# Four edits to a fused tower kernel: front angles reordered, A scalings handed from GpSimd to VectorE, a key panel split moved behind the token loop, one rotary product moved to VectorE

## The chip, the cores and the metric

One Trainium2 chip, 8 cores, each with four of the 32 images. The cores exchange nothing: every core builds all the weights that it needs and stores its own tokens. The metric is the device time of the slowest core in microseconds (us). Engines are named TensorE (PE in the rows, PEld for its weight loads), VectorE (DVE), ScalarE (ACT), GpSimd (POOL) and SyncE (SP), which here only issues DMAs.

## What is computed

The reference has three layers, for 32 images of 128 tokens and a class token, 1024 wide:

```python
# tokens: a diagonal state-space kernel, 64 modes, 128 channels h, 1024 positions l
Wc = W * (exp(dtL) - 1) * reciprocal((exp(dtL * 1024) - 1) * Lam)      # complex
K = einsum('chn,hnl->chl', Wc, exp(dtL[..., None] * arange(1024))).real
h = concat([cls_tok, K])                                              # 129 tokens
# attention: 32 query heads, 8 key heads of 32, rotary, causal; with 129 tokens the
# first 128 keys and the last 128 keys are always allowed, so no chunk is dropped
h = h + attention(layernorm(h), wq, wk, wv, wo)
# a linear layer whose weights are a sum of four sign matrices
h = h + layernorm(h) @ (sum_k alphas[k] * bases[k]).T
```

exp(dtL * l) is a magnitude times a cosine and a sine. The kernel splits l = d + 8c + 64a, with d, c, a from tables D (8 values), C (8) and A (16), so that each is a product of three such factors.

## The kernel before

The program is `prelude` (tokens, from line 102) and `transformer` (the rest). Each engine has its own instruction list; semaphores alone order them. A `link` on VectorE is a semaphore between two of its own instructions.

**Front.** VectorE computes the arguments `a`, then (lines 565 to 572) splits the row weights `alpha` into three bf16 parts, waiting for `alpha_loaded`, and says `parts_ready`. Then come `turns` (line 574), the angles D (579 to 581, `d_phase`), the angles y (585 to 588), the rounding of A's angles (590), and C's (593 to 600, `c_phase`), then the coefficients U. GpSimd first waits for `parts_ready` and makes the first `pick` (line 368), which TensorE needs for the products of the weights (`weights(n)`, line 699, eight chunks of 96 matmuls); then it makes A's angles (374), waits for `c_phase` (381), and scales C and D with the magnitudes (387, 390). ScalarE makes the magnitudes (437), copies the weight chunks out of PSUM (447), and takes the sines; `copy_weights(0)` and `copy_weights(1)` stand ahead of the sines of y.

**Token loop.** 16 steps (`STEPS`) of 8 channels. For step i VectorE makes U1*A1 (681), C1*D1 (682) and, when GpSimd's product is there, the sum G (685). GpSimd makes C2*D2 (416) and U2*A2 (417). Three buffers deep (`DEEP`): GpSimd's step i waits for TensorE's step i - 3. TensorE multiplies (719), ScalarE evicts (493), SyncE stores to `x_tok` (337) through three buffers. A1 and A2 are multiplied with their magnitudes in quarters, the first before the loop, the others ahead of steps 1, 4 and 7 (`A_QUARTERS`): A2 on GpSimd (394), A1 on VectorE (654). Into the loop are woven the last two weight chunks, the layer norm and transposes of the first two quarters of the rows (738, 487, 663: turned on TensorE, high part on ScalarE, low part on VectorE, `low_parts`), and the split of the value panel and the key panel of the attention weights into a high and a low part: highs on ScalarE (533), the low part of the key panel on VectorE ahead of step 9 (668, `key_low`), that of the value panel on GpSimd behind the loop (422), after `key_low`. TensorE's turn of the second quarter waits for nothing of these, its turn of the last one for the low parts of the second (`need(pe, low_ready, ...)`).

**Transformer.** One list of steps, `SEQ`, is written by hand, and every engine walks it and takes its own part. The first items are `ck` (class key, which waits for `key_low`), the key product in two halves (`kp`), and the transposes of the last two quarters (`x`, line 1345), whose layer norm statistics (1177) wait for rows read back from `x_tok`. Queries: TensorE multiplies (1311), VectorE writes query times cosine (1204) and a shuffled copy `rs` (1205), GpSimd multiplies `rs` with the sine (1091) and adds (1094, semaphore `roped`). The last query block, ("q", 7), stands in the fill of (2, 1), just ahead of `("sums", 8)`, three GpSimd adds of an output panel (1069), and of the low part of panel 8 on VectorE (1230); the scores of unit 3 (1405) wait for it. Then VectorE masks (1253), takes minima (1257), adds outputs to `x` (1296) and makes the low part of the attended rows (1241).

Of the kernel before, what the change touches and what calls it, by code (L numbers as in the profile page):

```python
# [101 lines left out]
def prelude(nc, mem, io, block, scope):  # L102
# [16 lines left out]
    SECOND_LOW_AFTER = 9  # L119
# [4 lines left out]
    with ExitStack() as ctx:  # L124
# [157 lines left out]
        def outer(v, n):  # L282
            e0, ne = E0[n], NEXP[n]
            return (v.unsqueeze(2).broadcast_to([P, H, ne]),
                    eshift[:, e0:e0 + ne].unsqueeze(1).broadcast_to([P, H, ne]))
# [63 lines left out]
        def _(pool):  # L349
# [20 lines left out]

            pool.wait_ge(parts_ready, 1)
            make_pick(range(0, 2))
            pool.wait_ge(turns_ready, 1)
            G_.tensor_tensor(grid(A2, NA), *outer(turns[:], "A"), ALU.mult).then_inc(a_phase, 1)

# [32 lines left out]
            for i in range(STEPS):  # L408
                norm_parts(i)
                if i in A_QUARTERS:  # L410
                    scale_a2(A_QUARTERS[i])

# [14 lines left out]
        def _(act):  # L427
# [31 lines left out]
            copy_weights(1)  # L459
# [3 lines left out]
            nc.scalar.activation(half2, two(sin_y[:, 2 * H:4 * H]), ACT.Square).then_inc(half2_ready, 1)  # L463
            act.wait_ge(d_phase, 1)
# [73 lines left out]
        def _(dve):  # L538
# [26 lines left out]
            dve.wait_ge(alpha_loaded, 32)  # L565
            V.tensor_copy(deltab[:], delta[:])
            for k in range(NPARTS):
                last = V.tensor_copy(alpha_part[:, :, k], alpha[k][:])
                if k + 1 < NPARTS:
                    link(last)  # L570
                    link(V.tensor_tensor(alpha[k + 1][:], alpha[k][:], alpha_part[:, :, k], ALU.subtract))
            last.then_inc(parts_ready, 1)
# [9 lines left out]

            dve.wait_ge(z_ready, 1)
# [81 lines left out]
            for i in range(STEPS):  # L665
                if i == SECOND_LOW_AFTER:
                    dve.wait_ge(mem["split_high"], 1)
                    V.tensor_tensor(mem["w1"][:, 1].rearrange("p i n -> p (i n)"), mem["stage"][1][:],
                                    mem["w1"][:, 0].rearrange("p i n -> p (i n)").bitcast(F32),
                                    ALU.subtract).then_inc(key_low, 1)  # L670
# [14 lines left out]
                V.tensor_tensor(G[u], pG[:], G2[u], ALU.add).then_inc(g_ready, 1)  # L685
            low_parts(1)
# [182 lines left out]
def transformer(nc, mem, io, block):  # L869
# [12 lines left out]
    ROPES = {step: i for i, step in enumerate(s for s in SEQ if s[0] in ("k", "q"))}  # L882
    HIGHS = {step: i for i, step in enumerate(s for s in SEQ if s[0] in ("x", "al", "y"))}

    with ExitStack() as ctx:
# [144 lines left out]
        def _(pool):  # L1030
# [6 lines left out]
            for step in SEQ:  # L1037
# [45 lines left out]
                elif kind in ("k", "q"):  # L1083
# [426 lines left out]
```

## Time and profile before

| | before |
|---|---|
| median of 3 runs | 321.69 us (320.96 to 322.05) |
| the profiled execution | 321.24 us |
| span of its slowest core (core 7; core 6 the same) | 319.4 us |
| spans of the eight cores | 316.4 to 319.4 us |
| TensorE, matmuls busy | 265.2 us (83%) |
| VectorE busy | 209.9 us (66%) |
| ScalarE busy | 163.9 us (51%) |
| GpSimd busy | 158.3 us (50%) |
| chain that ended last | TensorE 59%, GpSimd 17%, VectorE 9%, issue 5%, DMA 5%, ScalarE 4% |

The profile is one execution, taken on the slowest core. Busy shares are averages over stages with different limits: up to some 90 us the tokens are made, and TensorE is busy in part only; behind that it is busy nearly always. In the rows, a line gives the start in us from the span's start, the duration, the engine, the line of the kernel, the operation with what it writes and reads, a count where several are merged, and in brackets how long the engine was idle before and what ended that. "issue" is time in which an engine waited for nothing that the profile shows.

### The profile page before, as it was taken

What the parts mean: (1) busy time and instruction counts of PE and PEld (TensorE: products, weight loads), DVE (VectorE), ACT (ScalarE), POOL (GpSimd) and SP (SyncE); (2) the same over time, 40 slices, a digit from 0 to 9 for tenths busy, and PEclk for the clock granted to TensorE, in tenths of its full rate; (3) what the DMA queues carried; (4) which work ended last, traced back from release to release, by engine and by line L of the source; (5) the groups of instructions that cost most, each with busy time, mean ns of one, the idle gap of its engine ahead of it and who ended that gap; (6) DMA issues with size and microseconds to landing.
All of it is one profiled execution on the core that took longest, in us unless ns stands there. A gap on an engine that the chain in (4) does not pass through costs nothing.

```text
span 319.4 us, 7667 instructions; the slowest of 8 cores (316.4 to 319.4 us)
## 1 busy us (share of the span) xinstructions
PE 265.2 (83%) x3084; PEld 237.9 (74%) x3084; DVE 209.9 (66%) x371; ACT 163.9 (51%) x446; POOL 158.3 (50%) x129
## 2 busy tenths in 40 slices
PE   0347539557599999999999699999999989999996
PEld 0347438557498988997876367877887879999995
DVE  1899978999757744376949778796897654321111
ACT  2899807185725120037868867877987624300000
POOL 3568999979740375840595994000010437660000
PEclk9985557787999999999999989999999999999999
DMA  5956998764666672403133033000000040511111
GB/s 117 381 210 207 336 279 238 230 231 111 134 173 193 187 222 119 133 0 103 40 123 133 0 132 134 2 2 0 3 3 0 2 131 2 181 38 49 45 40 51
DMA packets 17203, 37.66 MB, mean 118 GB/s; under 512 B 9840, under 2 KB 12432, under 8 KB 13840
## 3 DMA queue, kind: packets, MB, share of 16 engines
q1 hardware_dynamic: 15872, 28.76, 30.2%
q0 software_dynamic: 1152, 8.39, 7.4%
q8 instruction: 25, 0.41, 0.5%
q14 instruction: 10, 0.08, 0.1%
q10 hardware_dynamic: 144, 0.02, 0.1%
HBM read 24.57 MB, written 8.40 MB: 103 GB/s over the span
## 4 chain that ended last, share of the span: by engine, by line
PE 59%; POOL 17%; DVE 9%; issue 5%; DMA 5%; ACT 4%; SPq 0%; DVEq 0%; POOLq 0%; ACTq 0%
PE pI L1311 32%; PE pS L1311 14%; POOL work L416 5%; POOL work L417 4%; PE pT L1416 4%; DMA p_delta<-in_delta 3%; PE pS L1405 2%; PE pO L1433 2%; ACT pr L1139 2%; PE pW L719 2%; POOL after_queries L1053 2%; POOL C L387 1%; DMA xn<-x_tok 1%; PE pI L1345 1%; POOL phase L394 1%
## 5 line engine op out<-in xcount | busy, mean ns | idle before, releaser
L1139 ACT ACTIVATE pr<-pr,top 128x128 f32<-128x128 f32 x128 | 49.5, 394 | 25.2 <-DVE top L1257 25.2
L1311 PE MATMUL pI<-w,th 128*128 128x256 f32 x208 | 39.2, 288 | 1.3 <-DVE x L1296 1.2
L699 PE MATMUL pW<-pick,base 128*128 128x32 bf16 x768 | 21.6, 187 | 21.8 <-POOL pick L368 17.6
L719 PE MATMUL pW<-work 128*64 128x64 f32 x512 | 23.6, 260 | 18.7 <-DVE work L685 9.5
L699 PEld LDWEIGHTS pW<-pick,base 128*128 128x128 bf16 x768 | 21.0, 103 | 22.4 <-POOL pick L368 17.7
L719 PEld LDWEIGHTS pW<-work 128*64 128x64 f32 x512 | 21.4, 171 | 20.6 <-issue 13.9
L1296 DVE TENSOR_TENSOR x<-pI,x 128x256 f32<-128x256 f32 x37 | 15.5, 420 | 31.3 <-PE pI L1311 31.3
L1091 POOL TENSOR_TENSOR rs<-rs,rope 128x512 f32<-128x512 f32 x10 | 18.7, 1874 | 31.4 <-DVE rs L1205 20.4
L1311 PEld LDWEIGHTS pI<-w,th 128*128 128x128 f32 x208 | 32.3, 191 | 2.5 <-DVE x L1296 1.5
L1151 ACT ACTIVATE pt<-pT 128x512 f32<-128x512 f32 x32 | 18.9, 592 | 20.7 <-PE pT L1416 14.5
L1311 PE MATMUL pI<-w,tl 128*128 128x256 f32 x104 | 29.4, 282 | 0.0
L1311 PE MATMUL pI<-wh,th 128*128 128x256 f32 x96 | 28.5, 297 | 0.0
L1311 PE MATMUL pI<-wl,th 128*128 128x256 f32 x96 | 27.3, 284 | 0.0
L1311 PE MATMUL pI<-wh,tl 128*128 128x256 f32 x96 | 27.2, 284 | 0.0
L1139 ACT ACTIVATION_READ_ACCUMULATOR pr<-pr,top 128x1 f32 x128 | 24.7, 193 | 0.0
L1253 DVE TENSOR_TENSOR pr<-pS,mask 128x512 f32<-128x512 f32 x32 | 21.6, 674 | 3.5 <-PE pS L1405 3.5
L1080 POOL COPY last_tokens<-rec 128x512 f32<-128x512 f32 x8 | 6.8, 852 | 34.1 <-DVE rec L1265 34.1
L1257 DVE TENSOR_REDUCE top<-pr 128x4 f32<-128x516 f32 x32 | 22.1, 691 | 1.1
L1416 PE MATMUL pT<-ident,pr 128*128 128x128 f32 x128 | 20.1, 281 | 2.7 <-ACT pt L1151 2.6
L1311 PEld LDWEIGHTS pI<-wh,th 128*128 128x128 f32 x96 | 18.5, 193 | 4.2 <-issue 4.2
L1311 PE MATMUL pI<-th,w 128*128 128x512 f32 x64 | 20.8, 397 | 0.0
L1311 PEld LDWEIGHTS pI<-w,tl 128*128 128x128 f32 x104 | 19.8, 191 | 0.0
(243 smaller groups left out, 774.7 us busy)
## 6 DMA issues: line engine op xcount, KB each, us to landing
stage<-in_panels SPq DMA_DIRECT2D x10, 1024.0 KB, 5.0
base<-in_bases POOLq DMA_DIRECT2D x8, 1024.0 KB, 9.7
wf<-wfs SPq DMA_DIRECT2D x4, 1024.0 KB, 6.3
stage<-wf SPq DMA_DIRECT2D x4, 1024.0 KB, 5.4
x<-x_tok SPq DMA_DIRECT2D x4, 512.0 KB, 9.1
out_tokens<-x SPq DMA_DIRECT2D x16, 128.0 KB, 2.3
x_tok<-xk SPq DMA_DIRECT2D x10, 128.0 KB, 3.7
wfs<-x_tok SPq DMA_DIRECT2D x2, 512.0 KB, 4.6
```

The source lines that it names most:

```text
L416: G_.tensor_tensor(b_view(B2[i % DEEP]), *b_product(C2, D2, i), ALU.mult).then_inc(b2_ready, 1)
L417: G_.tensor_tensor(g_view(G2[i % DEEP]), *g_product(U2, A2, i), ALU.mult).then_inc(g2_ready, 1)
L699: last = nc.tensor.matmul(pW[n % 2 if n < LATE else 1][:, i, OB * b:OB * (b + 1)], base[n % NBASE][:, b, P * i:P * (i + 1)], pick[:, NPART ...
L719: last = nc.tensor.matmul(pK[i % 2][64 * r:64 * r + NB * NA, q * NBT:(q + 1) * NBT], G[u][:, h * NB * NA:(h + 1) * NB * NA], b[u][:, h * N ...
L1091: nc.gpsimd.tensor_tensor(both(rs[r % 2][:]), both(rs[r % 2][:]), sin, ALU.mult).then_inc(sin_done, 1)
L1139: last = nc.scalar.activation(v, v, ACT.Exp, scale=-1.0, bias=top[par][:, 4 * j + m:4 * j + m + 1], accum_out=sums[par][:, 4 * j + m:4 * j ...
L1151: nc.scalar.activation(pt[j][:], pT[:], ACT.Copy).then_inc(pt_copied, 1)
L1253: V_.tensor_tensor(v, four(pS[j]), mask[:].unsqueeze(1).broadcast_to([P, 4, T]), ALU.add).then_inc(masked, 1)
L1257: V_.tensor_reduce(tops(top[par], j), with_zero(pr[par], j), AX.X, ALU.min).then_inc(top_ready, 1)
L1296: V_.tensor_tensor(res, bank[:, 0:PW], res, ALU.add).then_inc(item_taken, 1)
L1311: last = nc.tensor.matmul(out, lhs(a, i), rhs(b, i), start=(i == blocks.start and k == 0), stop=(i == blocks.stop - 1 and k == 2))
L1416: last = nc.tensor.transpose(pT[:, m * T:(m + 1) * T], pr[u % 2][:, c:c + T], ident[:])
```

## The change

Front: `turns` and D's angles are moved ahead of the alpha block on VectorE, A's angles ahead of the first `pick` on GpSimd, and `copy_weights(1)` behind the sines of y on ScalarE. Loop: after its quarter of A2, GpSimd waits for VectorE's quarter of A1. The low part of the key panel is taken out of the loop and put behind its last step, ahead of `low_parts(1)`. Rotary: for the last query block VectorE multiplies with the sine and adds; GpSimd skips it.

```diff
@@ gpsimd, front
+            pool.wait_ge(turns_ready, 1)
+            G_.tensor_tensor(grid(A2, NA), *outer(turns[:], "A"), ALU.mult).then_inc(a_phase, 1)
             pool.wait_ge(parts_ready, 1)
             make_pick(range(0, 2))
-            pool.wait_ge(turns_ready, 1)
-            G_.tensor_tensor(grid(A2, NA), *outer(turns[:], "A"), ALU.mult).then_inc(a_phase, 1)
-
             pool.wait_ge(a_round, 1)
@@ gpsimd, token loop
                 if i in A_QUARTERS:
                     scale_a2(A_QUARTERS[i])
+
+                    pool.wait_ge(a1_scaled, A_QUARTERS[i] + 1)
@@ scalar, front
             copy_weights(0)
-            copy_weights(1)
             act.wait_ge(y_phase, 1)
             nc.scalar.activation(sin_y, phase_y[:], ACT.Sin, scale=TURN).then_inc(y_sin, 1)
             act.wait_ge(y_sin, 1)
             nc.scalar.activation(half2, two(sin_y[:, 2 * H:4 * H]), ACT.Square).then_inc(half2_ready, 1)
+            copy_weights(1)
             act.wait_ge(d_phase, 1)
@@ vector, front: from behind the alpha block to ahead of it
+            dve.wait_ge(a_ready, 1)
+            V.tensor_scalar(turns[:], a[:, 1, :], 1.0 / TWO_PI, None, ALU.mult).then_inc(turns_ready, 1)
+            turns_p = pG[:, 0:H]
+            link(V.tensor_scalar(turns_p, a[:, 1, :], 1.0 / TWO_PI, None, ALU.mult))
+
+            k_d, k_y = whole[:, 2048:3072], whole[:, 3072:3584]
+            link(V.tensor_tensor(grid(pD[:], ND), *outer(turns_p, "D"), ALU.mult))
+            link(V.tensor_scalar(k_d, pD[:], MAGIC, MAGIC, ALU.add, ALU.subtract))
+            V.tensor_tensor(D2, pD[:], k_d, ALU.subtract).then_inc(d_phase, 1)
+
             dve.wait_ge(alpha_loaded, 32)
             V.tensor_copy(deltab[:], delta[:])
...
@@ vector, token loop
             for i in range(STEPS):
-                if i == SECOND_LOW_AFTER:
-                    dve.wait_ge(mem["split_high"], 1)
-                    V.tensor_tensor(mem["w1"][:, 1].rearrange("p i n -> p (i n)"), mem["stage"][1][:],
-                                    mem["w1"][:, 0].rearrange("p i n -> p (i n)").bitcast(F32),
-                                    ALU.subtract).then_inc(key_low, 1)
                 if i == LOW_AFTER:
                     low_parts(0)
...
                 V.tensor_tensor(G[u], pG[:], G2[u], ALU.add).then_inc(g_ready, 1)
+            dve.wait_ge(mem["split_high"], 1)
+            V.tensor_tensor(mem["w1"][:, 1].rearrange("p i n -> p (i n)"), mem["stage"][1][:],
+                            mem["w1"][:, 0].rearrange("p i n -> p (i n)").bitcast(F32),
+                            ALU.subtract).then_inc(key_low, 1)
             low_parts(1)
@@ transformer, gpsimd
+    LAST_ROPE = list(ROPES)[-1]
...
-                elif kind in ("k", "q"):
+                elif kind in ("k", "q") and step != LAST_ROPE:
@@ transformer, vector, end of rotary
+                if step == LAST_ROPE:
+                    dve.wait_ge(item_taken, number + 1)
+                    dve.wait_ge(roped, r)
+                    sin = rope[:, 1:2, :].broadcast_to([P, NB, T])
+                    V_.tensor_tensor(both(rs[r % 2][:]), both(rs[r % 2][:]), sin, ALU.mult).then_inc(sin_done, 1)
+                    dve.wait_ge(sin_done, r + 1)
+                    V_.tensor_tensor(rotated(step), rotated(step), rs[r % 2][:], ALU.add).then_inc(roped, 1)
```

## Rows read from the trace of the kernel before

**Rows 1.** Chain that ended last, core 7: start us, duration us, what.

```profile
1.65 8.45 DMA p_delta<-in_delta
...
25.16 1.24 POOL phase L381
...
39.88 1.32 POOL work L416
...
87.98 2.14 DMA x_tok<-xk
...
90.66 4.71 DMA xn<-x_tok
...
98.64 1.09 PE pI L1345 x8
```

**Rows 2.** Timeline, core 7, 10 to 20 us: start us, duration us, engine, instruction.

```profile
10.12 0.18 DVE L566 CAST p_deltab<-p_delta 128x32 bf16<-128x32 f32 x1 [0.51 <-DMA p_delta<-in_delta]
...
13.00 5.30 PE L699 MATMUL pW<-pick,base 128*128 128x32 bf16 x192 [13.00 <-POOL pick L368]
...
19.53 1.94 ACT L447 ACTIVATE wfs<-pW 128x1024 f32<-128x1024 f32 x2
```

**Rows 3.** Timeline, core 7: scalings of A1, and the GpSimd product beside the first.

```profile
43.03 0.95 DVE L654 TENSOR_TENSOR A<-A,mag 128x512 f32<-128x512 f32 x1
...
43.39 1.51 POOL L416 TENSOR_TENSOR work<-C,phase 128x512 f32<-128x512 f32 x1
...
59.23 4.95 DVE L654 TENSOR_TENSOR A<-A,mag 128x512 f32<-128x512 f32 x1
```

**Rows 4.** Timeline, core 7: the break in TensorE's step 5; GpSimd's step 9.

```profile
60.13 0.91 PE L719 MATMUL pW<-work 128*64 128x64 f32 x13 [2.01 <-issue]
...
65.72 1.07 POOL L416 TENSOR_TENSOR work<-C,phase 128x512 f32<-128x512 f32 x1 [2.09 <-PE pW L719]
```

**Rows 5.** Timeline of core 4, TensorE: the same break.

```profile
60.90 0.92 PE L719 MATMUL pW<-work 128*64 128x64 f32 x13 [3.66 <-issue]
```

**Rows 6.** Timeline, core 7: key panel part, and GpSimd's product beside it.

```profile
67.88 3.10 DVE L668 TENSOR_TENSOR w<-stage,w 128x2048 fp32r<-128x2048 f32 x1
...
68.79 3.10 POOL L417 TENSOR_TENSOR work<-U,phase 128x512 f32<-128x512 f32 x1
```

**Rows 7.** Timeline, core 7, 81 to 89 us: end of the token loop.

```profile
81.28 1.06 ACT L507 ACTIVATE D1a<-wfs 128x1024 f32<-128x1024 f32 x1 [2.05 <-DMA wfs<-x_tok]
...
82.24 1.06 POOL L417 TENSOR_TENSOR work<-U,phase 128x512 f32<-128x512 f32 x1
...
84.23 0.69 DVE L685 TENSOR_TENSOR work<-pG,work 128x512 f32<-128x512 f32 x1
...
86.05 4.57 POOL L422 TENSOR_TENSOR w<-stage,w 128x2048 fp32r<-128x2048 f32 x1
...
88.59 0.48 PE L1311 MATMUL pI<-w,ch 128*128 128x256 f32 x2
```

**Rows 8.** Timeline, core 7, 175 to 187 us: last query block and after.

```profile
175.75 2.27 DVE L1230 TENSOR_TENSOR w<-stage,w 128x2048 fp32r<-128x2048 f32 x1
...
175.94 3.22 POOL L1091 TENSOR_TENSOR rs<-rs,rope 128x512 f32<-128x512 f32 x1 [1.21 <-DVE rs L1205]
...
180.88 1.17 PE L1405 MATMUL pS<-KT,QT 32*128 32x128 f32 x32 [3.15 <-POOL QT L1094]
...
182.07 0.69 DVE L1253 TENSOR_TENSOR pr<-pS,mask 128x512 f32<-128x512 f32 x1 [2.04 <-PE pS L1405]
...
186.86 0.42 DVE L1296 TENSOR_TENSOR x<-pI,x 128x256 f32<-128x256 f32 x1 [2.05 <-PE pI L1311]
```

**Rows 9.** Busy time by engine, core 7: PE, PEld, DVE, ACT, POOL, granted clock, DMA.

```profile
181.00:186.00 5.00, 5.00 (x51) 2.89 (x52) 2.67 (x4) 1.70 (x8) 4.84 (x5) 0.66 0.11 16
```

**Rows 10.** The same of core 6.

```profile
182.00:187.00 5.00, 4.81 (x62) 3.69 (x63) 3.07 (x6) 2.00 (x10) 4.84 (x5) 1.00 0.00 0
```

**Rows 11.** Timeline of core 6, VectorE: the first output sum behind the masks.

```profile
186.60 0.42 DVE L1296 TENSOR_TENSOR x<-pI,x 128x256 f32<-128x256 f32 x1 [0.48 <-PE pI L1311]
```

More of the change, by code:

```diff
@@ L118, in prelude @@
     SPLIT_AFTER = (9, 5)
-    SECOND_LOW_AFTER = 9
     CHUNK_AFTER = {2: LATE, 5: LATE + 1}
@@ L572, in _ @@
             last.then_inc(parts_ready, 1)
-            dve.wait_ge(a_ready, 1)
-            V.tensor_scalar(turns[:], a[:, 1, :], 1.0 / TWO_PI, None, ALU.mult).then_inc(turns_ready, 1)
-            turns_p = pG[:, 0:H]
-            link(V.tensor_scalar(turns_p, a[:, 1, :], 1.0 / TWO_PI, None, ALU.mult))
-            k_d, k_y = whole[:, 2048:3072], whole[:, 3072:3584]
-            link(V.tensor_tensor(grid(pD[:], ND), *outer(turns_p, "D"), ALU.mult))
-            link(V.tensor_scalar(k_d, pD[:], MAGIC, MAGIC, ALU.add, ALU.subtract))
-            V.tensor_tensor(D2, pD[:], k_d, ALU.subtract).then_inc(d_phase, 1)
             dve.wait_ge(z_ready, 1)
```

## Prediction, made before the changed kernel was run

> **What bounds the kernel now.** I read the spans of the cores, then the chain of work that ended last, then the timeline of the stretches where that chain is not on TensorE. The chain [rows 1] has four parts. Up to 39.88 us it is VectorE and then GpSimd: VectorE waits for the small tables of the row weights (its DMA lands at 10.10), works until 25.1, and GpSimd takes over. From 39.88 the chain is the token loop of 16 steps, two GpSimd products each. From 87.59 the last tokens are evicted, stored (2.14 us), loaded again (4.71 us) and normalised. From 98.64 to the end TensorE is nearly always busy, except at 180.88, where the scores of unit 3 wait for the last roped query block. The four edits touch the first, second and last of these. The core shown is the slowest (span 319.4, core 6 the same, the others 316.4 to 318.8); the profiled execution took 321.24 us, 0.45 under the median of 321.69. The sum is made against 321.24.
>
> **Edit 1, angles first.** VectorE sat idle 0.51 us ahead of the first cast of the alpha block [rows 2]; that block (10.12 to 11.22) is now put behind the D angles, whose data is there at about 9.65. The order D, alpha, y costs the same sum, so everything VectorE does from y on comes 0.5 us earlier, and with it the C phases (25.09), on which GpSimd waits: -0.5 at the start of the loop. The idle time is that of this core; how late the table lands differs from core to core. What comes later: the parts of alpha are ready at about 15.0 instead of 11.3, so the first weight products start near 16.6 instead of 13.00; they take 5.30 [rows 2] and end near 21.9. ScalarE's first copy stood at 19.53, so it hardly waits (first chunk done 19.3), and the second copy now stands behind the sines of y, at about 22.9. Both are hidden, by the magnitudes of ScalarE before them and by the sines behind; the cover ends if the second chunk comes after about 24.5, and then each us costs one.
>
> **Edit 2, handed-over scalings.** Before, GpSimd went from its quarter of A2 straight to its next product while VectorE scaled its quarter of A1. In the first two cases VectorE got through and GpSimd's next product took 1.51 instead of 1.03 [rows 3]; in the third VectorE's product, started at 59.23, took 4.95, until GpSimd paused. Now GpSimd waits for VectorE: 0.55 from its own end to VectorE's, plus some 0.1 for the semaphore, and then runs at 1.03. The first two cases: 0.65 added, 0.48 removed, +0.2 each. The third: +0.65 for GpSimd, and VectorE is 4.0 earlier. Queued behind GpSimd's wait are the two products of the step. What of this reaches the path? Not much, because of TensorE: its step 5 is broken by 2.01 us in which nothing is waited for [rows 4], ahead of the same instruction in other cores (3.66 in core 4, [rows 5]), then come 2.7 us of a weight chunk, and step 6 ends at about 65.6. GpSimd's step 9 needs that step's buffer and stood idle 2.09 for it. TensorE's program is unchanged, so I keep the break. GpSimd reaches step 9 at about 64.3 by its own work (39.4, nine steps of 2.05, three quarters of 1.26, three waits of 0.65, one 0.56), still ahead of 65.7: all of edit 1 and edit 2 is swallowed there, in either direction. If the break were gone, 1.4 more would be won.
>
> **Edit 3, no key panel part in the loop.** The subtraction of 2048 columns took VectorE 3.10, and GpSimd's product beside it 3.10 too instead of some 1.05 [rows 6]. From step 9 at 65.7 I count seven steps of 2.05 and one 0.55: 80.6, against 83.30 [rows 7] (2.7 earlier; 2.05 of it is the stretched product, the rest a wait for TensorE behind it). VectorE's last sum follows at 80.65 and ends its queue slot at 81.25, where before it was at 84.83: 3.5 earlier. Then the moved instruction costs 2.27 (the like one in attention [rows 8]), since GpSimd, which needs its result, cannot collide with it. Behind it in VectorE's queue are the two low parts of the second quarter (0.64 each), and for these waits TensorE's last turn: 81.25 + 2.27 + 1.28 + 0.5 = 85.3 for the first item of the transformer, which stood at 88.59. That is 3.2 instead of 3.5 or more; the move gives back what it can. ScalarE must follow: it stood idle 2.05 at 81.28 for rows of the second quarter [rows 7], then 6.9 to the last eviction. Their load goes out after step 9's store; step 9 is evicted near 71.2 instead of 75.4, behind the last weight store (issued 67.3, landed near 73), so the rows land near 77.8 and the last eviction ends near 84.7 (88.22 before). With 10.4 from there to the transposes of the last rows (88.2 to 98.64, of which 2.14 + 4.71 are DMAs [rows 1]): 95.1. TensorE arrives at 85.3 + 9.55 = 94.9 (98.64 less 88.59, less the 0.5 that it waited). Against 98.64 the front wins 3.5; GpSimd's 4.57 for the value panel now start near 83.5 instead of 86.05, and its result comes in time. Bounds: 1.5 (rows late, a colder clock for the first items) to 4.8 (no break).
>
> **Edit 4, the last query product on VectorE.** Before: GpSimd's sine product was issued at 175.94 beside VectorE's 2.27 us panel part and took 3.22, the sum 1.59, and TensorE stood idle 3.15 [rows 8]. On VectorE an instruction of this shape takes 0.69 [rows 7]. Both inputs are in SBUF, as in [rows 3], and GpSimd is not empty: its three sums of an output panel (some 1.2 each, which is the 3.22 less the 2.08 that it had waited), formerly behind the rope, now start at about 174.8. In [rows 3, 8] the engines mostly took turns at the end of one instruction: so the product from 176.05 to 176.6, a sum of GpSimd, and the add from 177.8 to 178.4. The scores then start at 178.45, 2.4 sooner. But VectorE has 1.4 us of work more plus 1.3 of waiting, and everything of its queue moves back by 2.7: the panel part, the low part of the attended rows with its own wait, then the masks that stood at 182.07 [rows 8]. Its idle time up to 186.86 was 2.04 + 2.05 in core 7, where TensorE's granted clock after the pause was 0.66 of full speed over 5 us, so for some of it at the lower level [rows 9], and 2.04 + 0.48 in core 6, where it stayed at 1.00 [rows 10, 11]. So core 7 gains 4.1 - 2.7 = 1.4, core 6 -0.2. The slowest core sets the time; I take +0.5 gained. Bounds: the three sums all in between (-1.8) and none (+2.6).
>
> The Trainium skill, "SBUF — State Buffer", section Who interferes with whom, speaks against this edit: a VectorE instruction with two SBUF inputs and a GpSimd instruction that reads SBUF exclude each other for the whole instruction, whichever is first. The 4.95 of [rows 3] and the 3.22 of [rows 8] agree. Taken strictly in issue order it gives the -0.2 of core 6, without it VectorE would pay only 1.4 and the gain would be 1.1 to 2.7.
>
> **Sum:** 321.24 - 3.5 - 0.5 = 317.24, so 317.3.
>
> **Rivals.** (a) The front gains little. VectorE's loop ends only 1 to 2 earlier, because ScalarE and the DMAs of the rows set the last evictions, and the key part stands ahead of TensorE's last turn with its whole 3.55. For it: ScalarE's idle 2.05 [rows 7]; against it: the load is issued off an eviction that itself moves 4 us. Front 1.2, rope 0: 320.0. (b) Everything opens: TensorE's break shrinks or falls elsewhere and step 9 goes on at 64.3 (1.4), and GpSimd lets VectorE through at the rope (1.6 instead of 0.5): 317.24 - 2.5 = 314.8. (c) Slower, by pauses like that of [rows 4]. The programs of VectorE and GpSimd change, and an empty stretch of 2.0 to 3.7 us on either of them in the token loop, or on VectorE from 182 to 193, would lie wholly on the path. One is paid by the 4.0 won; two, of 3.66 and 2.01, give 317.24 + 5.67 = 322.9. It decides from 4.0 us of such pauses. Against it: the profile before shows on VectorE and GpSimd no idle time in the loop that a partner does not explain.
>
> **How the numbers follow.** Forecast 0.52, (a) 0.19, (b) 0.21, (c) 0.08. A measurement of this kernel can tell about 0.3%, 0.97 us, from no change: faster means under 320.7. Forecast and (b) are faster whole, (a) for about half, the rest of (a) is no change with a little of (c): 0.83, 0.11, 0.06. The range reaches from (b), 314.7, to the slow side of (a), 320.5, where a run at the median's level is counted in.
>
> **What would show it.** D's first angle near 9.9 in VectorE's timeline, and the C phases 0.5 earlier; third A1 scaling about 0.9 long; TensorE's break still in step 5 and GpSimd's step 9 still at 65.7; no GpSimd product above 1.6 in the loop; its end near 80.6; key part 2.3 long after the last sum; first transformer item near 85.3; x(3) transposes near 95. At the rope: scores near 178.5, and VectorE's first output sum at about 181.9 after subtracting the front's 3.5 in core 7. Wrong, if step 9 moves, if the front's win at 98.64 is under 2, or if VectorE's waits at the rope exceed 1.3.

## The result, and the profile after

| | before | after |
|---|---|---|
| median | 321.69 us (5 runs, 320.96 to 322.69) | 319.51 us (5 runs, 318.12 to 320.2) |
| ratio | 1 | 0.991, 95% interval 0.989 to 0.994 |
| profiled execution | 321.24 us | 319.51 us |
| spans of the cores | 316.4 to 319.4, mean 318.3 | 312.5 to 317.7, mean 314.8 |

The kernel got faster by 2.2 us by the medians, where 4.0 had been forecast. Ratios, and means of spans over all runs of a kernel, leave out the runs in a slower state of the chip (here the one of 320.2), medians do not. In the profiled execution the mean core gained 3.5 us of span, the slowest 1.7. Which core is slowest changed: it was 7 (and 6), now it is 3, and core 7 gained 6.1 (319.4 to 313.3). In the other four runs of the changed kernel the slowest core was 6, 4, 4 and 0, so what is said of core 3 below explains one execution.

The shares of the chain, from the page (core 3):

```profile
PE 65%; DVE 10%; POOL 9%; ACT 6%; issue 5%; DMA 5%; DVEq 0%; ACTq 0%; POOLq 0%
```

The chain of core 3, answering to [rows 1]:

```profile
0.74 6.78 DMA logdt<-in_log_dt
39.93 1.32 POOL work L416
...
80.91 2.13 POOL p_rstd L404
...
84.68 1.97 PE pW L737 x8
...
178.49 1.93 issue
...
181.99 1.42 PE pO L1440 x8
```

GpSimd's share of the chain fell from 17% to 9%, since from 57.84 to the root at 80.91 the chain now runs over TensorE, ScalarE, a store and a load, and no longer over GpSimd's products. Three things are new. The chain begins with the step sizes (`log_dt`), not with the row weights' table. The root of one column on GpSimd stood on it before too, with 0.56 at 85.54, followed by the last eviction, its store and its load; now it is 2.13 long, and TensorE's turn and its first items stand behind it. And at the end of the rope stands the product with V, where the scores had been.

**Front.** The timeline of core 3, VectorE, ScalarE and TensorE, answers to [rows 2]:

```profile
7.55 0.16 DVE L548 TENSOR_TENSOR lam<-small 128x1 f32<-128x1 f32 x1 [7.55 <-DMA logdt<-in_log_dt]
...
14.33 0.17 DVE L576 CAST p_deltab<-p_delta 128x32 bf16<-128x32 f32 x1
...
22.54 2.60 DVE L600 SCALAR_TENSOR_TENSOR C<-phase,small 128x1024 f32<-128x1024 f32 x2
...
23.42 1.01 ACT L447 ACTIVATE wfs<-pW 128x1024 f32<-128x1024 f32 x1
...
17.11 5.28 PE L698 MATMUL pW<-pick,base 128*128 128x32 bf16 x192 [17.11 <-POOL pick L367]
```

The alpha block waits for nothing now, and the weight products and both copies are hidden as forecast. Before, the loop started 29.75 us after the first cast of the alpha block (core 7: 10.12 and 39.88; cores 0 and 4 the same). Now it starts 32.4 us after VectorE's first instruction (core 3: 7.55 and 39.93; in core 0, 5.73 and 38.14). So a core starts the sooner the sooner its `log_dt` lands: 36.85 to 39.93 us over the cores, against 38.89 to 40.36 before. Core 3, where it lands last, starts at 39.93, hardly sooner than the 40.36 of core 3 before.

**Token loop.** Core 3, VectorE, then GpSimd with its step 9 last, then TensorE's break, for [rows 3, 4]:

```profile
59.73 0.88 DVE L654 TENSOR_TENSOR A<-A,mag 128x512 f32<-128x512 f32 x1
...
58.79 1.26 POOL L392 TENSOR_TENSOR phase<-phase,mag 128x512 f32<-128x512 f32 x1
60.68 1.07 POOL L416 TENSOR_TENSOR work<-C,phase 128x512 f32<-128x512 f32 x1 [0.63 <-DVE A L654]
...
64.76 1.07 POOL L416 TENSOR_TENSOR work<-C,phase 128x512 f32<-128x512 f32 x1
...
59.52 0.81 PE L718 MATMUL pW<-work 128*64 128x64 f32 x13 [0.92 <-issue]
```

The scaling takes 0.88 instead of 4.95, and GpSimd's wait for it is 0.63. TensorE's break is where it was, 0.92 us long, and GpSimd begins step 9 with no wait at all (in cores 5 and 6 it still waited 1.11 and 0.21).

**End of the loop.** The same core, VectorE, GpSimd, ScalarE, TensorE; [rows 7] before. The line in the second box is the root in core 3 before:

```profile
80.34 2.28 DVE L682 TENSOR_TENSOR w<-stage,w 128x2048 fp32r<-128x2048 f32 x1
...
80.91 2.12 POOL L404 TENSOR_TENSOR p_rstd<-p_var,minus_half 128x1 f32<-128x1 f32 x1 [1.29 <-ACT p_var L518]
...
83.06 0.29 ACT L522 ACTIVATE p_bias<-p_mean,p_rstd 128x1 f32<-128x1 f32 x1 [1.96 <-POOL p_rstd L404]
...
84.68 1.97 PE L737 MATMUL pW<-ident,wfs 128*128 128x128 f32 x8 [2.28 <-ACT wfs L524]
86.30 0.78 PE L1318 MATMUL pI<-w,ch 128*128 128x256 f32 x2
...
97.67 1.03 PE L1352 MATMUL pI<-ident,xn 128*128 128x128 f32 x8
```

```profile
85.00 0.55 POOL L406 TENSOR_TENSOR p_rstd<-p_var,minus_half 128x1 f32<-128x1 f32 x1 [1.50 <-ACT p_var L518]
```

The key part is 2.28 long, as forecast, but while it runs, the root of the layer norm of the rows that TensorE turns last (`p_rstd`, one column, 0.55 or 0.56 long in every core before) does not get through: it is 2.12 long, to 0.41 behind the key part's end. ScalarE waits 1.96 for it, TensorE 2.28 for ScalarE, and the turn takes 1.97 instead of the 1.09 of core 3 before. Two stretches behind it, then one of core 7 before; a line has the stretch, its length, the busy time of PE, PEld, DVE, ACT and POOL with the number of instructions, the granted clock, and the DMA share and rate:

```profile
84.00:87.00 3.00, 2.32 (x11) 2.32 (x12) 1.91 (x5) 2.08 (x5) 3.00 (x1) 0.50 0.37 84
87.00:90.00 3.00, 3.00 (x16) 3.00 (x15) 1.66 (x3) 0.29 (x1) 1.20 (x4) 0.50 0.18 43
```

```profile
87.00:90.00 3.00, 2.28 (x21) 2.26 (x21) 1.77 (x5) 2.32 (x5) 3.00 (x1) 1.00 0.62 148
```

TensorE is at the lower level, 1.2 GHz, for all of these six microseconds, after two idle stretches (1.46 and 2.28). In core 7 before, the same items had 1.00 throughout; in cores 0, 2, 5 and 6 before, the turn was already 1.60 to 1.97 long.

**The rope.** Core 3, VectorE, then GpSimd, ScalarE and TensorE; [rows 8] before:

```profile
174.07 0.73 DVE L1205 STREAM_SHUFFLE rs<-pI 128x512 f32<-128x512 f32 x1
174.84 0.69 DVE L1215 TENSOR_TENSOR rs<-rs,rope 128x512 f32<-128x512 f32 x1
175.56 1.64 DVE L1217 TENSOR_TENSOR QT<-QT,rs 128x512 f32<-128x512 f32 x1
177.13 3.36 DVE L1237 TENSOR_TENSOR w<-stage,w 128x2048 fp32r<-128x2048 f32 x1
180.41 0.74 DVE L1248 SCALAR_TENSOR_TENSOR tl<-ob,vcol,th 128x512 fp32r<-128x512 f32 x1
...
186.23 0.42 DVE L1303 TENSOR_TENSOR x<-pI,x 128x256 f32<-128x256 f32 x1 [2.11 <-PE pI L1318]
...
175.02 3.32 POOL L1069 TENSOR_TENSOR wsum<-wsum,stage 128x512 f32<-128x512 f32 x2
...
181.25 0.60 ACT L1121 ACTIVATE ob<-pO 128x512 f32<-128x512 f32 x1 [2.33 <-DVE tl L1248]
...
177.26 1.17 PE L1412 MATMUL pS<-KT,QT 32*128 32x128 f32 x32 [0.59 <-DVE QT L1217]
...
181.99 1.42 PE L1440 MATMUL pO<-pt,V 128*32 128x512 f32 x8 [2.30 <-ACT ob L1121]
```

The scores start 2.46 after the end of the shuffle instead of 5.02, in every core. But the next product, with V, starts at 7.18 or 7.19 after it, in every core, where before it was at 6.71 to 8.08 (7.09 in core 7): it needs ScalarE's copy of the outputs before it out of PSUM (`ob`), this one the low part of the attended rows (`tl`), and that one stands in VectorE's queue behind the rope and a panel part that was stretched from 2.27 to 3.36.

### The profile page after: what moved, and what is told of

Read it like the earlier page. It is cut to its first block, busy times and chain, and to the rows that moved or that the text cites. A ratio compares the mean times of both kernels' runs of the same rounds, so it can differ in the third digit from the quotient of the medians.

```text
span 317.7 us, 7669 instructions; the slowest of 8 cores (312.5 to 317.7 us)
## 1 busy us (share of the span) xinstructions
PE 264.6 (83%) x3084; PEld 238.5 (75%) x3084; DVE 206.6 (65%) x373; ACT 163.5 (51%) x446; POOL 153.3 (48%) x127
## 4 chain that ended last, share of the span: by engine, by line
PE 65%; DVE 10%; POOL 9%; ACT 6%; issue 5%; DMA 5%; DVEq 0%; ACTq 0%; POOLq 0%
PE pI L1318 35%; PE pS L1318 16%; PE pT L1423 4%; PE pS L1412 2%; PE pO L1440 2%; DMA logdt<-in_log_dt 2%; POOL work L416 2%; POOL after_queries L1053 2%; DMA wfs<-x_tok 2%; POOL C L385 2%; ACT pr L1139 1%; PE pI L1352 1%; POOL work L417 1%; DMA x_tok<-xk 1%; PE pW L718 1%
## 5 line engine op out<-in xcount | busy, mean ns | idle before, releaser
L698 PE MATMUL pW<-pick,base 128*128 128x32 bf16 x768 | 21.1, 184 | 22.4 <-POOL pick L367 17.6
L698 PEld LDWEIGHTS pW<-pick,base 128*128 128x128 bf16 x768 | 20.5, 102 | 22.9 <-POOL pick L367 17.7
L718 PE MATMUL pW<-work 128*64 128x64 f32 x512 | 21.2, 243 | 16.4 <-DVE work L680 8.4
L718 PEld LDWEIGHTS pW<-work 128*64 128x64 f32 x512 | 19.1, 155 | 18.1 <-issue 14.9
L1091 POOL TENSOR_TENSOR rs<-rs,rope 128x512 f32<-128x512 f32 x9 | 15.5, 1721 | 31.1 <-DVE rs L1205 19.2
L1139 ACT ACTIVATION_READ_ACCUMULATOR pr<-pr,top 128x1 f32 x128 | 24.7, 193 | 0.0
```

Source lines behind the costliest of these rows:

```text
L698: last = nc.tensor.matmul(pW[n % 2 if n < LATE else 1][:, i, OB * b:OB * (b + 1)], base[n % NBASE][:, b, P * i:P * (i + 1)], pick[:, NPART ...
L718: last = nc.tensor.matmul(pK[i % 2][64 * r:64 * r + NB * NA, q * NBT:(q + 1) * NBT], G[u][:, h * NB * NA:(h + 1) * NB * NA], b[u][:, h * N ...
L1091: nc.gpsimd.tensor_tensor(both(rs[r % 2][:]), both(rs[r % 2][:]), sin, ALU.mult).then_inc(sin_done, 1)
L1139: last = nc.scalar.activation(v, v, ACT.Exp, scale=-1.0, bias=top[par][:, 4 * j + m:4 * j + m + 1], accum_out=sums[par][:, 4 * j + m:4 * j ...
```

## Experiments

All ran beside the kernel before; each ratio is against it. Figures per core are from the profiled execution of each, and a mean is over its eight cores, unless it is said to be over all runs. Four short names: **start** is GpSimd's first product of the loop, **last sum** the end of VectorE's last G, **x(3)** the start of the transposes of the last quarter of the rows, **shuffle** the end of the last one.

### The four edits alone

Edit 1 alone (the front of the changed kernel, everything else as before):

```diff
+            (turns, D's angles ahead of the alpha block; A's angles ahead of the first pick)
-            copy_weights(1)
             act.wait_ge(y_phase, 1)
...
+            copy_weights(1)
             act.wait_ge(d_phase, 1)
```

> The first edit alone: angles of D and A ahead of the alpha block, second weight copy behind the sines of y. Theory T: the token loop started 29.75 us after the small table landed, in every core, and starts 32.4 after VectorE's first instruction (the landing of log_dt) with the edit; the landing differs by core from 4.3 to 7.8. So the loop starts 1.2 sooner in the mean of the cores, but in the core with the latest landing only 0.3 to 0.5 sooner; the loop behind keeps its 43.4 us, the time falls by 0.3 to 1.0: 320.7 to 321.4. Rival: the loop is set by TensorE's break (same instruction) whatever the start, and nothing is won: 321.7 to 322.

320.88 us, ratio 0.997 (0.996 to 0.998). The mean start is 38.92 against 39.49, though `log_dt` landed 0.46 later in this execution than in the one before the change (VectorE's first instruction at 6.51 and 6.05). The third scaling is 0.87 or 0.88 in two cores, still 4.95 or 4.96 in five, and as long as 7.01 in one:

```profile
57.51 7.01 DVE L653 TENSOR_TENSOR A<-A,mag 128x512 f32<-128x512 f32 x1
```

Edit 2 alone:

```diff
                     scale_a2(A_QUARTERS[i])
+                    pool.wait_ge(a1_scaled, A_QUARTERS[i] + 1)
```

> The second edit alone: GpSimd waits for VectorE's quarter of A1. Expected by the prediction: the third scaling at 0.9 to 1.0 instead of 4.95 us, GpSimd 0.2 to 0.65 later per quarter, and nothing of it on the path, since GpSimd's step 9 waited for TensorE anyway: loop as long as before (43.4 from GpSimd's first product to its last), time 321.2 to 322.2. Rival: VectorE's 4 us late third scaling is what set the loop; then the loop is 1 to 2 us shorter and the time 319.8 to 320.8.

320.05 us, ratio 0.995 (0.992 to 0.997): it pays 0.5%, where my forecast gave it nothing. Two lines of core 7 at GpSimd's step 9 and its last product of the loop; the scaling ahead of them took 0.87. The line in the second box is core 7 before the change:

```profile
64.08 1.07 POOL L418 TENSOR_TENSOR work<-C,phase 128x512 f32<-128x512 f32 x1
65.11 3.13 POOL L419 TENSOR_TENSOR work<-U,phase 128x512 f32<-128x512 f32 x1
...
79.96 1.05 POOL L419 TENSOR_TENSOR work<-U,phase 128x512 f32<-128x512 f32 x1
```

```profile
75.09 1.07 POOL L416 TENSOR_TENSOR work<-C,phase 128x512 f32<-128x512 f32 x1 [0.64 <-PE pW L719]
```

Step 9 stays where it was on the mean (64.95, before 64.81), as forecast. But behind it, GpSimd does not wait for TensorE any more. Before, the scaling of 4.95 and the key part of 3.10 left VectorE late, and GpSimd, beside the wait of [rows 4], stood idle for TensorE again, 0.64 at 75.09 in core 7; in core 3 it stood 1.39, 0.36 and 0.65. From step 9 to GpSimd's last product it is 16.91 instead of 18.12 on the mean. And VectorE's last sum comes 0.8 behind that instead of 1.3.

That it is the late scaling that costs this, the cores without edit 2 show too. In some of them the third scaling got through at once (0.87 or 0.88; two cores with edit 1 alone, one with edit 4 alone) or early (2.91, core 4 before). In all of these, and in every core with edit 2 alone, it is 16.9 from step 9 to the last product. In every core of these kernels with a scaling of 4.95 or more it is 17.6 to 22.0, the 21.3 and 22.0 with the scalings of 7.01.

Edit 3 alone:

```diff
-                if i == SECOND_LOW_AFTER:
-                    (low part of the key panel)
...
                 V.tensor_tensor(G[u], pG[:], G2[u], ALU.add).then_inc(g_ready, 1)
+            (low part of the key panel)
             low_parts(1)
```

> The third edit alone: the key panel's low part behind the loop. Expected: no GpSimd product of 3 us in the loop, the loop 2.0 to 2.7 shorter than the 43.4 before, then 2.3 more on VectorE behind it, which delays the low parts of the second quarter and, where the root of GpSimd falls into it, that too (up to 2.7 instead of 0.55): of the 2.0 to 2.7 only 0.5 to 1.5 reaches TensorE, time 320.2 to 321.2. Rival: all of it is given back, 321.5 to 322.2.

322.84 us, ratio 1.003 (1.000 to 1.006). Alone it wins nothing, and rather loses: both outcomes that I had written down were faster. The root is stretched in all eight cores (1.25 to 2.67). Core 2, GpSimd and TensorE:

```profile
81.39 2.67 POOL L405 TENSOR_TENSOR p_rstd<-p_var,minus_half 128x1 f32<-128x1 f32 x1 [0.73 <-ACT p_var L517]
...
85.72 1.97 PE L736 MATMUL pW<-ident,wfs 128*128 128x128 f32 x8 [2.84 <-ACT wfs L523]
```

Nor does the loop win what it could, for the third scaling is again 4.95 or 4.96 in five cores and 7.0 in two. From step 9 to GpSimd's last product these take 16.9 to 20.2; the one core where it was 0.87 takes 14.86, as every core of the changed kernel does. On the mean it is 18.1 before, 16.9 with edit 2, 17.7 with edit 3, and 14.9 with all four edits: edits 2 and 3 together shorten the loop by more than the sum of their parts.

Edit 4 alone (the rope of ("q", 7) on VectorE):

> The kernel before with the fourth edit alone. Theory M: scores 2.5 us sooner after the shuffle, then TensorE idle about 2.3 ahead of the product with V, first output sum at shuffle + 11.3 to 12.0; time 0 to 1.5 slower than before, 321.7 to 323.2. Rival R: 0.5 to 1.4 faster, 320.3 to 321.2.

321.65 us, ratio 0.999 (0.996 to 1.001): no difference. Core 0 has the same picture as the changed kernel: scores early, the product with V late (7.18 or 7.19 in every core).

```profile
179.01 1.17 PE L1413 MATMUL pS<-KT,QT 32*128 32x128 f32 x32 [0.58 <-DVE QT L1218]
...
183.73 1.93 PE L1441 MATMUL pO<-pt,V 128*32 128x512 f32 x8 [2.29 <-ACT ob L1122]
```

### One edit undone

Edit 4 undone:

> The changed kernel with its fourth edit undone: the last query block is roped on GpSimd again. Theory M (the stall only moved): in the changed kernel the scores of unit 3 start 2.46 us after the last shuffle instead of 5.02, but the next product (pt times V) then waits 2.30 for ScalarE's copy ob, which waits for the low part of the attended rows, queued on VectorE behind the low part of panel 8. So from the shuffle to VectorE's first output sum it was 11.3 to 12.0 us in all cores, against 9.4 to 11.0 before. M expects here the scores at shuffle + 5.0 again, the first output sum at shuffle + 9.4 to 11.0, and a time 0 to 1.5 us below the changed kernel's: 318.0 to 319.5. Rival R (the prediction): the edit wins 0.5 (up to 1.4 in cores whose clock fell), so this kernel is 0.5 to 1.4 slower than the changed one: 320.0 to 320.9.

319.82 us, ratio 0.992 (0.989 to 0.995), the same as with it (0.991). The scores are back at 5.02 after the shuffle. From shuffle to the end of the span it takes 143.1 on the mean, with edit 4 143.3.

Edit 3 undone:

> The changed kernel with edit 3 undone: the key panel's low part stands again ahead of step 9 of VectorE's loop; edits 1, 2 and 4 stay. Theory A, the prediction's: behind the loop the part costs little, inside it 3 us, so this kernel needs 322.2, ratio to the kernel before about 1.00. Theory B, from the traces: edit 3 shortened the loop by about 4 us (VectorE's last sum ends at 82.65 with edit 2 alone and at 78.70 with all four, mean of eight cores, 0.6 of that from edit 1), but from that sum to the transposes of the last rows it takes 15.65 in the changed kernel and 12.9 with edit 2 alone. With edit 3 undone the loop then ends near 82.1, the transposes stand near 95.0 (94.35 in the changed kernel), and the time is about 320.1, ratio 0.995; ScalarE's root p_rstd takes 0.55 in every core and TensorE's last turn 1.09 in most. Theory C: edit 3 is worth nothing once edit 2 is in, time 319.5, ratio 0.991, the sum of the parts measured alone (0.3, 0.5 and 0.1%).

319.2 us, ratio 0.989 (0.982 to 0.995). The time can't be told from that of the changed kernel, nor can the mean span over all runs (314.5, changed 314.6); with edit 3 paying 0.6, 320.1 had been expected. The root is 0.55 or 0.56 in every core again, and TensorE's last turn 1.09 in four. In core 7 the granted clock was 1.00 from 82 to 92 us.

### The key part's place

If the collision with the root takes back what edit 3 wins, one place further down should give it: by then the root is done. `low_parts(1)`, for which TensorE waits too, then comes first.

```diff
             dve.wait_ge(mem["split_high"], 1)
...
+            low_parts(1)
             (low part of the key panel)
-            low_parts(1)
```

> The changed kernel with the key panel's low part one place later on VectorE, behind the two low parts of the second quarter. Theory K (the place of the moved part costs): in the changed kernel GpSimd's reciprocal root for the last layer norm took 2.12 us instead of 0.55 in core 3 (2.61 and 1.48 in cores 1 and 6), because it meets the key part at the shared SBUF port, and in the other five cores TensorE waits up to 1.54 for the low parts behind the key part; its last turn then runs at the lower clock in every core. K expects the root at 0.55 in all cores, TensorE's wait ahead of the turn at most 1.3, the turn at most 1.6 long, and the first item after it 0.7 to 2 sooner after the loop's end; time 318.0 to 319.0. Rival N (what is won is waited for again): the first item waits for the key part itself, which now ends 1.3 later, and the statistics behind it; time as the changed kernel's, 319.2 to 320.

318.32 us, ratio 0.989 (0.984 to 0.995). The interval overlaps that of the changed kernel (0.989 to 0.994), so the ratios alone do not separate the two. The mean span over all runs is 313.3, 1.4 under that of the changed kernel. In the profiled execution it is 1.8 under it: start to x(3) is 1.7 shorter, the start 0.8 later, and shuffle to end 0.8 shorter, where this move changes nothing. The key part, the root, the turn and the first item in core 1:

```profile
81.26 2.28 DVE L683 TENSOR_TENSOR w<-stage,w 128x2048 fp32r<-128x2048 f32 x1
...
79.77 0.55 POOL L404 TENSOR_TENSOR p_rstd<-p_var,minus_half 128x1 f32<-128x1 f32 x1 [0.41 <-ACT p_var L518]
...
81.98 1.09 PE L737 MATMUL pW<-ident,wfs 128*128 128x128 f32 x8 [0.42 <-ACT wfs L524]
83.65 0.47 PE L1318 MATMUL pI<-w,ch 128*128 128x256 f32 x2 [0.58 <-issue]
```

The root is 0.55 or 0.56 in all eight cores. The turn is 1.09 in four of them; in the other four it is still 1.92 to 1.97, where at most 1.6 had been expected. What this place costs is up to 0.72 that TensorE is idle ahead of its first item in four cores. In core 1 it is 0.58, and the item starts 0.11 behind the key part's end; that it waits for the key part is read from the kernel, the profile names no releaser.

### The panel part at the rope

If the low part of the attended rows holds the product with V, the panel part should go behind it:

```diff
-        ... (2, 2): [("low", 8), ("split", 9)], ...
+        ... (2, 2): [("split", 9)], ...
...
+            if (u, j) == (2, 3):
+                s += [("low", 8)]
             if u >= 1 and j == 3:
                 s += [("a", u - 1), ("ac", u - 1)]
```

> The changed kernel with the low part of panel 8 moved behind the low part of the attended rows of unit 0 on VectorE (one place in the hand-written order). Theory M: ScalarE's copy ob no longer waits for the 2.3 to 3.4 us of the panel part; TensorE's wait of 2.30 ahead of the product with V falls to under 0.5, the clock stays up, and VectorE's first output sum comes at shuffle + 9 to 10 instead of 11.3 to 12.0; time 317.5 to 318.7. Rival Q (VectorE's queue is the bound there): the masks behind are as late as before, the first output sum stays at 11 or later and the time at 319.2 to 320.

316.44 us, ratio 0.984 (0.980 to 0.988). Core 0, VectorE, ScalarE and TensorE:

```profile
172.47 1.76 DVE L1250 SCALAR_TENSOR_TENSOR tl<-ob,vcol,th 128x512 fp32r<-128x512 f32 x1
174.15 2.28 DVE L1239 TENSOR_TENSOR w<-stage,w 128x2048 fp32r<-128x2048 f32 x1
...
174.32 0.60 ACT L1123 ACTIVATE ob<-pO 128x512 f32<-128x512 f32 x1
...
175.07 1.06 PE L1442 MATMUL pO<-pt,V 128*32 128x512 f32 x8
```

In every core the product with V starts 4.9 after the shuffle instead of 7.2, the first output sum 9.2 instead of 11.3 to 12.0, and from shuffle to the end it takes 140.7 instead of 142.8 to 144.0. The 2.5 us that edit 4 won for the scores are there, once the panel part is out of the way. Is it the order alone? The same order with the rope on GpSimd:

> The changed kernel with edit 4 undone and, besides, the low part of panel 8 behind the low part of the attended rows in VectorE's list. It tells whether the 3 us won by that order (316.44, ratio 0.984) need the rope on VectorE. Theory A, the order alone does it: GpSimd's sine product and its sum run with no panel part beside them, 1.1 to 1.6 each, so the scores of unit 3 start 2.6 to 3.2 after the shuffle (5.02 before), the product with V at 5.3 to 5.9 (7.19 in the changed kernel), the first output sum near 9.2 to 9.5; time 316.4 to 316.9, ratio 0.983 to 0.985. Theory B, edit 4 is worth its 2.5 us as soon as the panel part is out of its way: the scores stay near 5.0 after the shuffle here, the first output sum at 11 or more, and the time is 319, ratio 0.992.

319.85 us, ratio 0.991 (0.988 to 0.995). Neither theory holds whole. The landmarks are those of theory A: the scores start at 2.76, the product with V at 4.8 and the first output sum at 9.4, nearly as in the run above. The time is that of theory B. The loss comes later. Core 0, GpSimd, then TensorE:

```profile
178.44 4.59 POOL L1070 TENSOR_TENSOR wsum<-wsum,stage 128x512 f32<-128x512 f32 x2
...
182.99 4.97 POOL L1054 TENSOR_TENSOR w<-stage,w 128x512 fp32r<-128x512 f32 x4
187.91 0.61 POOL L1081 COPY last_tokens<-rec 128x512 f32<-128x512 f32 x1
...
188.57 1.11 PE L1425 MATMUL pO<-ident,last_tokens 128*128 128x128 f32 x4 [2.14 <-POOL last_tokens L1081]
```

GpSimd, with two rope instructions more, makes its sums beside VectorE's panel part. Two of the sums take 4.59 instead of the 3.36 of the run above, its own panel part ends at 187.96, and TensorE waits 2.14 to 2.16 for the copy, in all eight cores; in the run above it does not wait there. From shuffle to the end it is 143.1. So each half is worth nothing alone, and the two together 2.4 to 3.

### Both, and the other way round

> The changed kernel with edit 3 undone and the low part of panel 8 behind that of the attended rows: edit 3 measured a second time, against the kernel with this order and edit 3 (316.44, ratio 0.984), and as a candidate for the best version. If edit 3 as it stands nets 0.6 (theory B of the run with edit 3 undone alone) this takes 317.0, ratio 0.986; if it nets the 3 of the prediction, 319.4, ratio 0.993; if nothing, 316.4. The version with the key panel's part behind the low parts of the rows (315.45, ratio 0.979) should stay ahead of all three.

317.74 us, ratio 0.986 (0.980 to 0.991): edit 3 measured again, undone here in the kernel with the panel part behind `tl`. It is worth 1.3 there by the medians, 0.9 by the mean spans (313.5 and 312.6), 0.6 by those over all runs (313.0 and 312.4), but the intervals of the two ratios overlap.

Both moves, the key part behind `low_parts(1)` and the panel part behind `tl`:

> The changed kernel with both one-place moves of the runs before: the key panel's low part behind the two low parts of the second quarter, and the low part of panel 8 behind the low part of the attended rows. If the two stalls are separate in time and place (the root and TensorE's last turn near 80 us, ScalarE's copy ob near 175 us), each keeps its part: the root at 0.55 in all cores, first item 3.5 to 4.1 after VectorE's last sum, product with V at shuffle + 4.92 and first output sum at shuffle + 9.2 in all cores, time 315.0 to 316.3, below low8_behind_tl's 316.4. Rival: the key move alone was not told from the changed kernel beyond doubt (318.3 against 319.5, wide interval), and wins nothing that the slowest core keeps: 316.2 to 317.

315.45 us, ratio 0.979 (0.976 to 0.981). It is faster than both kernels: 6.2 us under the median of the one before, 4.1 under that of the changed one, and its interval is clear of the changed kernel's (0.989 to 0.994). Against the kernel with the panel part's move alone (0.984, 0.980 to 0.988) the intervals just overlap; the mean span over all runs is 311.2 against 312.4.

What the kernels need from start to last sum and on to x(3), mean of eight cores, worked out from their timelines:

| kernel | start to last sum | to x(3) | both |
|---|---|---|---|
| before | 44.7 | 13.9 | 58.7 |
| edit 1 | 44.9 | 13.4 | 58.3 |
| edit 2 | 43.1 | 12.9 | 56.0 |
| edit 3 | 43.2 | 16.5 | 59.7 |
| changed, edit 3 undone | 43.8 | 14.2 | 58.0 |
| changed | 40.7 | 15.7 | 56.4 |
| changed, key part behind the low parts | 41.0 | 13.7 | 54.7 |
| the same, panel part behind `tl` too | 41.6 | 13.5 | 55.0 |

## Why the prediction was right, and where it was wrong

The time, 319.51, lies in the range, and "faster" was right. The gain was about half of the forecast, though, and three of its four terms were wrong; some of the errors cancel, so that the time came that near was in part luck. All three signs that I had named for being wrong were there: step 9 moved, the front's win at x(3) was 1.0 in the slowest core, under 2, and VectorE waited 2.11 at the rope, over 1.3.

**Edit 1, right in mechanism, wrong for the core that counts.** The 0.51 us of idle time was that of core 7. What a core wins is the time that VectorE had stood idle for its small table: 0.26 to 2.68, on the mean 1.06. The mean start came 1.5 sooner, 0.5 of it only because `log_dt` landed sooner in that execution (VectorE's first instruction at 5.56 instead of 6.05); in core 3 it came 0.4 sooner. The products of the weights and the copies were hidden, as costed.

**Edit 2, wrong: "all of edit 1 and edit 2 is swallowed there, in either direction".** GpSimd's own pace was right: 24.9 us from start to step 9 by my sum (its terms add up to 24.7), 24.83 in core 3. But step 9 did not stay at 65.7; it came at 64.76 in core 3 and at 63.04 on the mean. TensorE's break was not a fixed thing: still ahead of the same instruction, it was 0.37 to 1.45 us long instead of 1.19 to 3.66. And I looked for the effect only up to step 9, while the 4.0 us that VectorE got back let the loop run free behind it. Alone, this edit shortens the way to x(3) by 2.7 us (58.7 to 56.0) in the profiled execution, the largest single gain, and the time by 0.5%, some 1.7 us; I had priced it at nothing. The 0.64 that GpSimd had waited for TensorE behind the key part I had put down to edit 3; it goes with edit 2.

**Edit 3, wrong in one sentence: "since GpSimd, which needs its result, cannot collide with it".** The instruction that waits for the key part cannot. The one queued ahead of it can: `p_rstd`, once 0.55 us long and seen nowhere in my reading. The loop did end early, at 79.63 against 80.6 forecast, the last sum at 80.42 against 81.25, and the key part was 2.28. Then the first item of the transformer stood at 86.30, not 85.3, and from there to x(3) TensorE needed 11.37 us, not 9.55, at a granted clock of 0.50 for the first 3.7. Together these make x(3) 97.67 and not the 94.9 at which my sum had TensorE arrive. In the five cores where the root was through in time, TensorE's last turn waited up to 1.54 for the low parts behind the key part, and was 1.62 to 1.94 long. By the table, edit 3 shortens the loop by 3.1 (43.8 to 40.7) and gives 1.5 back behind it; the 1.6 that is left is in the profiled executions, and the times of the two kernels don't show it. Alone it shortens the loop by 1.5 and gives back 2.6. The bound "a colder clock for the first items" stood in my text, at the far end of a range, without a row to say when.

The Trainium skill, "SBUF — State Buffer", section Who interferes with whom, has the rule that bears on this: a VectorE instruction with two inputs in SBUF and a GpSimd instruction that reads SBUF exclude each other for the whole instruction. The traces agree even for a GpSimd instruction of one column: 2.12 instead of 0.55, and 0.55 again in every core once the key part stands behind it. I had applied the rule to the edit at the rope and not to this one.

**Edit 4, wrong: the mask's wait was not the next one.** The scores came at 2.46 after the shuffle, 2.4 forecast. GpSimd's sums stood beside the rope as supposed, and the panel part was beside them. I had sent the low part of the attended rows back by 2.7 and costed only what follows on VectorE's own queue. Its reader on another engine was missing: ScalarE's `ob`, and through it the product with V. VectorE's first output sum, forecast at 9.6 after the shuffle for core 7, came at 12.0. The term is 0, not 0.5: with and without edit 4 the time is the same in both pairs (0.999 alone; 0.991 and 0.992).

**Sum.** Against the span of the slowest core, 319.4 to 317.7: x(3) 98.64 to 97.67, 1.0; x(3) to shuffle 0.1; from there to the end 143.5 to 142.9, 0.6. On the mean core the front gave 3.8, 0.5 of it by the sooner landing of `log_dt`, so about the 3.5 of my sum, but from terms quite unlike mine. The slowest core of this execution kept a quarter of that because it had the latest `log_dt` and a stretched root as well.

**The rivals.** (a), the front gaining little, gave 320.0 and came nearest in time, but not by its mechanism: the last eviction did not wait for rows, but for the root. (b) was half right, the break did shrink. (c) did not happen: the loop has no unexplained stretch on VectorE or GpSimd in core 3.

**TensorE's break.** The traces have more on it than the rows that I read. Its end follows a packet of 16 KB on the DMA queue that the profile calls "q8 instruction". In core 7 before, that queue has one packet between 57 and 58 us:

```profile
q8 instruction: 1, 0.02, 6.0%
```

It starts at 57.62 and takes 0.97, and the break ends at 60.13. In the profiled executions of all thirteen kernels, 104 cores, TensorE goes on 2.2 to 2.7 us after such a packet starts, while the break itself is 0.2 to 4.3 long. Nor is it ahead of the same 13 matmuls always: in three of the 104 cores it stands 127 matmuls further on in TensorE's program, within step 6, and there is again a packet 2.3 to 2.7 ahead of its end. So TensorE most likely waits for its own next instructions. No run was made to test that, and what sets the packet's start is open.

**A scaling beside GpSimd's products** takes 0.87 to 0.89 where it gets in ahead of the next of them. Where it does not, it ends 0.54 to 0.56 behind the last of two (2.91), four (4.95 to 4.97) or six (7.00 or 7.01) products that GpSimd runs without a pause, in every core of the four kernels without edit 2. What decides whether it gets in at first is open.

## What to carry to other kernels

When an instruction is moved to where it may collide, list what the other engine has queued ahead of the instruction that waits for it, even the smallest, and who reads that. When an engine's queue moves back, follow every semaphore that its instructions raise to the first reader on another engine; the reader on the same queue is only one of them. And where eight cores must all finish, an edit that ties the start to another transfer gives each core another gain: count with the latest landing of that transfer, not with the core shown. Which core has it changes from one execution to the next (3 here, 7 with edit 1 alone, 1 with edit 4 undone).

## What was not expected of the hardware

- A GpSimd root on one column waited through most of a VectorE subtraction of 2048 columns: 1.2 to 2.7 us instead of 0.55, in three cores of the changed kernel and in all eight with edit 3 alone.
- A VectorE product waited through four GpSimd products run without a pause, 4.95 us, in most cores without the handover, and through six, 7.0 us, in four, against 0.88 where GpSimd waited for it. One wait on a semaphore was worth half a per cent.
- TensorE's break of 0.4 to 3.7 us in the two kernels, with nothing waited for, ended 2.3 to 2.6 us after a 16 KB packet on an instruction queue had started, in every core.
